# Shared expert's weights loaded and split over batches one to seven instead of five to seven

### Which function is being tuned?

```python
x = x + xattn(layernorm(x), ctx, ctx)      # 32 query heads of 16, 8 key/value heads, scale 1/sqrt(16)
h = layernorm(x)
scores = softmax(h @ gate_w); topk_w, topk_idx = top_k(scores, 2)
g = silu(einsum('td,edh->teh', h, w_gate)) * einsum('td,edh->teh', h, w_up)
routed = einsum('teh,ehd,te->td', g, w_down, comb)
shared = silu(h @ sw_gate) * (h @ sw_up) @ sw_down      # sw_gate, sw_up: 512 x 704, sw_down: 704 x 512
x = x + routed + shared
```

### What was edited?

GpSimd's loop over batches is written out (the other engines keep theirs). The loads of pieces 0 and 1 move from the start of batch five to batches one and two, behind the values. Pieces 0 to 3 are subtracted one a batch in batches two to five; pieces 4 to 7 stay two each in batches six and seven. As before, each subtraction is followed by the loads of the piece two further on.

```diff
-SPLIT_TURNS = {5: (0, 1, 2, 3), 6: (4, 5), 7: (6, 7)}
+LOAD_TURNS = {1: 0, 2: 1}
+SPLIT_TURNS = {2: (0,), 3: (1,), 4: (2,), 5: (3,), 6: (4, 5), 7: (6, 7)}
...
             def turn(b, n):
-                if n == min(SPLIT_TURNS):
-                    for k in range(2):
-                        splitter.load_high(k, sh)
-                        splitter.load_stage(k)
                 if n + 2 < B:
...
                 if n + 1 < B:
                     values(b + 1, n + 1)
+                if n in LOAD_TURNS:
+                    splitter.load_high(LOAD_TURNS[n], sh)
+                    splitter.load_stage(LOAD_TURNS[n])
                 if n == B - 1:
 
                     shared_weights(SPLIT_TURNS[n])
...
                 if n in SPLIT_TURNS and n < B - 1:
-                    shared_weights(SPLIT_TURNS[n][:2])
+                    shared_weights(SPLIT_TURNS[n])
                 for st in range(ST):
                     add_out(b, n, 0, st)
-                if n == min(SPLIT_TURNS):
-                    shared_weights(SPLIT_TURNS[n][2:])
-            each_batch(pool, turn)
+            for b in range(B):
+                turn(b, b)
```

### Where does the old version spend its time?

One profiled execution on the slowest core, in us unless ns is written; L12 is line 12 of the kernel. 1 busy time (PEld: TensorE's weight loads), 2 busy tenths in 40 slices (PEclk: granted clock), 3 DMA queues, 4 the chain that ended last, 5 costly groups with the idle time before them and its releaser, 6 DMA issues.

```text
span 768.3 us, 17746 instructions
## 1 busy us (share of the span) xinstructions
PE 718.3 (93%) x6106; PEld 564.4 (73%) x6107; DVE 456.2 (59%) x941; ACT 298.5 (39%) x510; POOL 356.0 (46%) x414
## 2 busy tenths in 40 slices
PE   2778999999899899989999999999999999999998
PEld 1334455455455458779899999999999999989986
DVE  6968888888699866884433333333333333466445
ACT  5366777777576853321121222221222222222111
POOL 4234636636789522456607466277153700065120
PEclk9999999999999999999999999999999999999999
DMA  7955555555978893344427777677474822176331
GB/s 242 298 112 156 154 124 157 161 111 157 304 197 250 243 283 113 104 144 175 185 70 213 226 226 232 198 251 233 157 214 162 232 71 67 42 195 195 95 120 55
DMA packets 115332, 133.00 MB, mean 173 GB/s; under 512 B 6960, under 2 KB 87344, under 8 KB 115280
## 3 DMA queue, kind: packets, MB, share of 16 engines
q1 hardware_dynamic: 90144, 72.12, 32.4%
q0 software_dynamic: 25136, 60.17, 26.1%
HBM read 82.98 MB, written 49.02 MB: 172 GB/s over the span
## 4 chain that ended last, share of the span: by engine, by line
PE 81%; DVE 9%; DMA 3%; ACT 2%; issue 2%; SPq 1%; POOL 1%; ACTq 0%; DVEq 0%; POOLq 0%
PE ps_c L1903 20%; PE ps_c L1863 11%; PE ps_y L1926 11%; PE ps_y L1886 9%; PE ps_out L1000 7%; PE ps_max L974 6%; PE ps_score L987 5%; PE ps_c_last L1863 4%; PE ps_x L1827 3%; DVE maxes L705 3%; PE ps_job L953 2%; PE ps_c_last L1916 2%; DMA ctx_cur<-in_ctx_dram 1%; ACT out_t L621 1%; DMA q_stack<-max_rows 1%
## 5 line engine op out<-in xcount | busy, mean ns | idle before, releaser
L705 DVE TENSOR_REDUCE maxes<-ps_max 128x2 f32<-128x512 f32 x224 | 148.1, 683 | 24.4 <-PE ps_max L974 22.5
L628 ACT ACTIVATE probs<-ps_score 128x1024 f32<-128x1024 f32 x128 | 130.9, 1025 | 40.3 <-PE ps_score L987 39.8
L1903 PE MATMUL ps_c<-w_high,x_high 128*128 x312 | 104.2, 334 | 0.0
L1903 PE MATMUL ps_c<-w_high,x_low 128*128 x312 | 101.0, 324 | 0.0
L1903 PE MATMUL ps_c<-w_low,x_high 128*128 x312 | 100.9, 323 | 0.0
L1180 POOL TENSOR_TENSOR w_low<-stage,w_high 128x704 fp32r<-128x704 f32 (+2 forms) x64 | 86.1, 1370 | 24.6 <-DMA w_high<-in_L_ffn_w_gate_dram 20.9
L1667 DVE TENSOR_TENSOR hidden<-ps_c,gated 128x352 f32<-128x352 f32 x39 | 20.5, 525 | 128.1 <-ACT gated L1570 128.1
L974 PE MATMUL ps_max<-k_stack,q_stack 96*32 96x256 bf16 (+1 forms) x1096 | 91.0, 280 | 2.4 <-DVE maxes L705 2.3
L974 PEld LDWEIGHTS ps_max<-k_stack,q_stack 96*32 96x32 bf16 (+1 forms) x1096 | 42.4, 98 | 66.1 <-DVE maxes L705 28.4
L1000 PE MATMUL ps_out<-probs,v_aug 128*32 128x256 f32 x1024 | 81.8, 391 | 7.3 <-ACT out_t L621 7.2
L987 PE MATMUL ps_score<-q_stack,k_stack 98*32 98x512 bf16 (+1 forms) x616 | 80.2, 390 | 5.5 <-DMA q_stack<-max_rows 5.4
(11 more groups left out here) (210 smaller groups left out, 1459.8 us busy)
## 6 DMA issues: line engine op xcount, KB each, us to landing
q_stack<-q_scr SPq DMA_DIRECT2D x14, 768.0 KB, 6.0
x_sorted<-zero SPq DMA_DIRECT2D x8, 1280.0 KB, 12.0
x_in<-x_sorted SPq DMA_DIRECT2D x39, 256.0 KB, 2.8
y_sorted<-to_sort SPq DMA_DIRECT2D x39, 256.0 KB, 2.5
w_high<-in_L_ffn_w_gate_dram POOLq DMA_DIRECT2D x8, 704.0 KB, 5.6
w_high<-in_L_ffn_w_up_dram POOLq DMA_DIRECT2D x8, 704.0 KB, 6.7
stage<-in_L_ffn_w_gate_dram POOLq DMA_DIRECT2D x8, 704.0 KB, 5.0
stage<-in_L_ffn_w_up_dram POOLq DMA_DIRECT2D x8, 704.0 KB, 5.4
```

The lines of the kernel that those rows point to most:

```text
L628: nc.scalar.activation(probs[:, k % 2, tc], ps_score[:, tc], ACT.Exp, scale=SCALE).then_inc(exp_done, 1)
L705: nc.vector.tensor_reduce(maxes[:, k // HALF, st, h:h + 2], ps_max[:, pair], AX_X, ALU.max).then_inc(max_taken, 1)
L1903: last = nc.tensor.matmul(bank[:, 0:HID], x_part[:, c], w_part(P, cols), start=(c == 0 and k == 0), stop=(c == EC - 1 and k == 2))
```

### How fast was the old version?

| | |
|---|---|
| median of 3 runs | 769.32 us (767.37 to 769.72) |
| the profiled execution | 770.06 us, its span 768.3 us |
| busy over the span | PE 718.3 us (93%), DVE 456.2 (59%), ACT 298.5 (39%), POOL 356.0 (46%) |
| PE busy and granted clock, 150 to 200 us | 47.95 of 50 us, 1.00 |
| PE busy and granted clock, 200 to 225 us | 21.51 of 25 us, 0.93 |
| PE busy and granted clock, 225 to 250 us | 23.37 of 25 us, 1.00 |
| mean busy share of the DMA engines: 100 to 150, 150 to 200, 200 to 225, 225 to 250, 250 to 275 us | 0.55, 0.68, 0.82, 0.89, 0.89 |
| context load, issue to landing: 120 to 180 us, 186 to 222 us | 2.9 us (median of 2), 8.7 us (one) |
| subtractions of the shared pieces | first at 215.4 us, last at 258.3 us |
| first matmul with a shared low part | 282.1 us |

### Faster or slower?

The edit cost 0.63% of the run time.

The changed kernel took 773.53 us (median of 12 runs, 770.26 to 777.01) beside 769.11 us for the kernel before (12 runs, 767.14 to 771.40). The ratio is 1.0063 with a 95% interval of 1.0046 to 1.0080: slower by 4.4 us, where 4.0 us of gain were forecast. The profiled execution took 773.88 us, its span is 772.0 us.

The account below looks back on a forecast made before the run. The prediction took TensorE's pace, 28.24 us a batch, to bound attention, with batch five the exception. Its sum: 769.3 - 4.7 (burst gone) + 0.7 (batches two and three) = 765.3 us, range 763.3 to 769.5.

Parts of the forecast that it names:

- The burst in batch five costs about 4.7 us, and the change gives it back: Attention, batch five: 32.97 us, 4.7 us too long beside the first two pieces' loads; moving them gains about 4.7 us.
- Attention's end moved the end of the kernel: After attention: what follows depends on attention's end and should shift with it; no size of its own.
- A piece comes back as GpSimd's time, and the batches absorb it: Attention: a piece costs GpSimd 6.9 us; idling of 4.64 us, about twice a batch, lets batches three to five absorb one.
- 0.7 us for batches two and three, on the context load: Batches two and three: second load moves beside the context load, slack some 2 to 3 us; 0.7 us allowed.
- three stalls at 4.7 us each, about 774 us: Batches two to four: spread loads meet context loads, stalling TensorE; a third stall gives about 774 us; slower by over 0.3%: 0.08.

### Why was the prediction wrong?

**The main cause.** The changed kernel is slower because the bytes of the first two weight pieces, 1.4 MB each, now move in batches one and two at the very time when the next stack (960 KB) is reloaded and the row maxima (16 KB) are sent, and TensorE needs both at the next batch's start, 6.8 and 5.6 us after the maxima are issued. The maxima took 9.47 and 9.44 us, TensorE stood still for 2.76 and 3.96 us and ran on a granted clock of 0.50 over the 5 us after that; batches one and two became 5.56 and 6.69 us longer. With the same transfers at the same place cut to 8 columns each (and the rest of these weights set to zero by ScalarE before 7 us, so that part of the shared expert's weights is left out), these batches took 28.12 and 28.45 us and the kernel 764.96 us, ratio 0.9938 to the kernel before instead of 1.0063. In batch two the load of the third piece also lies beside the stall; its share in the 3.96 us was not separated.

**"The burst in batch five costs about 4.7 us, and the change gives it back": right.** Batch five went from 31.96 to 27.27 us, 4.69 us less, and batch six gave 0.73 us more that was not forecast. Attention's end moved the end of the kernel, as forecast: from the last copy of attention's results on, all traces take 485.7 to 487.5 us. With the bytes of the two pieces taken away, which leaves little but this gain, the kernel took 764.96 us beside 769.47 us for the kernel before, 4.5 us less.

**"A piece comes back as GpSimd's time, and the batches absorb it": the step that failed.** The prediction priced a piece at 6.9 us of GpSimd's time against 4.64 us of idling, twice a batch. It put the first piece's load in batch one at nothing and allowed 0.7 us for batches two and three. Batches three and four did absorb their pieces (+0.22 and -0.15 us), and no wait of TensorE ends at GpSimd's work. But batches one and two cost 12.25 us. What a piece takes there is the DMA engines: its six transfers took 2.7 to 8.3 us each from issue to landing in batch one, beside the reload. In its sum the prediction asked only in batch two, and only of the context load, which transfer with a deadline would lie beside a piece. A mean would not have warned it: in the kernel before, these engines' busy share is 0.55 from 100 to 150 us, but 1.00 from 107 to 112 us and 0.02 from 114 to 119 us. In the changed kernel it is 1.02 while TensorE waits, from 104 to 107 us.

**"0.7 us for batches two and three, on the context load": mis-sized and put on the wrong transfer.** This was the only cost in the sum, and in its place the runs showed 12.25 us. In the changed kernel no wait of TensorE in attention ends at a context load; the row maxima stopped it, in batches one and two, which became 5.56 and 6.69 us longer. The Trainium skill, page "DMA: Bandwidth & Descriptors", section "Issuing engines are not separate DMA queues", says that DMAs started by the scalar, sync or gpsimd engine all run on the same 16 engines and interleave. The trace agrees: with the weights on GpSimd's queue, the stack's key part on SyncE's took 9.2 us for 6.4 us (median of two), its query part 8.1 us for 5.9 us.

**The rival "three stalls at 4.7 us each, about 774 us"** had the kind right (spread loads each meet a transfer with a deadline, and the clock makes each stall dearer than its wait), but named context loads in batches two to four. Two stalls on the row maxima, at 5.6 and 6.7 us, did it. That its time is near the measured 773.53 us is luck, and its sum is wrong: at 4.7 us each one stall cancels the gain of 4.7 us, two give 774.0 us and three 778.7 us. So two collisions, not three, were enough to lose, and a slowdown of over 0.3% had been given only 0.08, although the profile before showed the mechanism at work in batch five.

**Other explanations, tried.** Writing out GpSimd's loop alone changed nothing (ratio 1.0002, 0.9980 to 1.0024). Sending the row maxima ahead of the stack reload left the time at 774.63 us: TensorE then waited 6.4 us for the stack instead. Writing near-empty transfers of GpSimd at the changed kernel's place, with the real loads behind the first-half outputs, left 0.4 us of waits for the row maxima, though its time was 774.14 us: it pushed the second piece's load fully over a context load, which took 12.45 us. Moving the two loads some 11 us later, behind the first-half outputs, took the waits off the row maxima and put 5.2 us of waits on the context load: 770.97 us, still slower than the kernel before. So the place decides which transfer suffers, and the bytes decide that one does. Whether a place exists where a whole piece harms nothing in batches one and two was not tried; in the kernel before the engines' share is 0.02 from 114 to 119 us, a stretch in which neither the change nor the experiments issued a piece in batch one.

### What carries over to other kernels?

A background load costs the DMA engines more than the engine that issues it: before moving one, write down for the new place every transfer with a deadline that runs beside it, from issue to the moment its user wants it, and compare that slack (6.8 us here, for the row maxima in batch one) with its present landing plus the time of the new bytes. No run here tested such a sum, so how well it forecasts is open. A mean DMA share hides the collision; take it in stretches as short as the transfers. A burst spread into several batches gives several chances of a collision, and a stall of TensorE costs more than its wait, since the granted clock falls behind it: 2.76 us of waiting cost 5.56 us, 3.96 us cost 6.69 us, and the 3.04 us in batch five of the kernel before went with 4.7 us.

### What did the hardware show that was not expected?

The price of a short standstill: after 2.76 us and 3.96 us without work the granted clock of TensorE was 0.50 in the next 5 us and 0.85 or 0.69 in the 5 us after, although it was busy for 4.5 to 5 us of each. In the kernel before the same kind of wait, 3.04 us, left a granted clock of 0.66 over the 5 us from 205 us on.

A memset on GpSimd held up a tiny step of VectorE. In the kernel with the first two pieces cut to 8 columns and their rest set to zero by GpSimd at the start, VectorE's second step of the reciprocal root, on 128x2 elements, took 2.37 us where it takes 0.17 us in the kernel before. VectorE's timeline:

```profile
5.75 2.37 DVE L88 TENSOR_SCALAR rstd<-var 128x2 int32<-128x2 int32 x1
8.16 0.17 DVE L90 TENSOR_SCALAR var<-var 128x2 f32<-128x2 f32 x1
```

GpSimd's timeline of the same kernel:

```profile
5.64 2.46 POOL L434 MEMSET sh_stage<- 128x2816 f32 x1
```

The step began 0.11 us after the memset and ended with it, at 8.1 us. The Trainium skill, page "SBUF — State Buffer", section "Who interferes with whom", says that a tensor_scalar of VectorE can, in a two-port mode, use the port pair it shares with GpSimd, and that whichever instruction is first keeps the pair to its end. The trace agrees with it here, down to the end of the memset; which mode the step ran in, the trace does not show. With the zeros written by ScalarE the kernel took 764.96 us instead of 767.14 us.
